# Context, Wo, w1 and w2 taken in transposed layout, and Wkq folded from the unlevelled Wq

### What is the reference?

```python
h = layernorm(x)
q = h @ Wq.T + bq;  k = ctx @ Wk.T + bk;  v = ctx @ Wv.T + bv
s = (q @ k.T) / sqrt(256)              # 2048 x 1601
s = keep_top_32_of_each_row(s)         # the rest is -inf
x = x + (softmax(s) @ v) @ Wo.T + bo
h = layernorm(x)
h = gelu(bitlinear(h, w1, b1))         # w1: 1024 x 256, ternary weights, int8-like activations
x = x + bitlinear(h, w2, b2)           # w2: 256 x 1024
```

### Which lines change?

The host hands over the context, Wo, w1 and w2 transposed. The turns of the context and of Wo on TensorE, with their evictions, and the two DMA transposes of w1 and w2 are gone; the high and low parts of the context are made from the loaded tile in the four key chunks, in place of seven blocks of 256 rows. Wkq is folded from Wq as it was loaded; the shift of Wq's rows goes through a small product with Wk of its own (the function fold_query_shift), and is added as a bias when Wkq is split. The levelled Wq, which the key bias still takes, is a copy, made after the low part of Wkq. TensorE's warming work becomes 7 products of ones in place of 22 turns of the identity. The loads are in another order: the context in four chunks, x, Wv and Wo between them. The remaining order of the engines is kept, but for one eviction of values that now comes ahead of two of weights.

```diff
-WARM = 22
...
+WARM = 7
...
-    ctx_rows = ctx.rearrange("a s d -> (a s) d")
+    ctx_cols = ctxT.rearrange("(c p) s -> p c s", p=P)
...
-        ctx_in = [sem(f"ctx_in_{k}") for k in range(len(CTX_PARTS) + 1)]
...
+        ctx_in = [sem(f"ctx_in_{c}") for c in range(SC)]
...
@@ -267,19 +266,10 @@
                     ins = pe.transpose(bank[0:src.shape[1], at:at + rows], src, ident[0:rows, 0:rows])
                 full(ins, job)
 
-            def turn_context(k):
-
-                pe.wait_ge(ctx_in[sum(hi <= 2 * k for _, hi in CTX_PARTS)], 16)
-                blocks = []
-                for b in range(2 * k, min(2 * k + 2, SB)):
-                    rows = P if b < SB - 1 else S_LAST
-                    blocks += [(ctx_sb[0:rows, b, c * P:(c + 1) * P], c * D + (b - 2 * k) * P) for c in range(DC)]
-                turn_blocks(("ctx", k), EARLY, blocks)
-
             def fold_queries():
 
+                pe.wait_ge(wq_in, 16)
                 pe.wait_ge(wk_in, 16)
-                pe.wait_ge(wq_step, 3 + DC)
                 bank = fill("wkq", EARLY)
                 for j in range(DC):
                     for o in range(DC):
@@ -287,6 +277,17 @@
                                         W_rows["q"][:, o, :], start=(o == 0), stop=(o == DC - 1))
                 full(ins, "wkq")
 
+            def fold_query_shift():
+
+                pe.wait_ge(wk_in, 16)
+                pe.wait_ge(wq_step, 3)
+                bank = fill("shift", EARLY)
+                for j in range(DC):
+                    for o in range(DC):
+                        ins = pe.matmul(bank[:, j:j + 1], W_rows["k"][:, o, j * P:(j + 1) * P], wq_shift[:, o:o + 1],
+                                        start=(o == 0), stop=(o == DC - 1))
+                full(ins, "shift")
+
             def fold_key_bias():
 
                 pe.wait_ge(wq_step, 3 + DC)
@@ -294,7 +295,7 @@
                 bank = fill("k_bias", EARLY)
                 for j in range(DC):
                     for o in range(DC):
-                        ins = pe.matmul(bank[:, j:j + 1], W_rows["q"][:, o, j * P:(j + 1) * P], bk_col[:, o:o + 1],
+                        ins = pe.matmul(bank[:, j:j + 1], wq_level[:, o, j * P:(j + 1) * P], bk_col[:, o:o + 1],
                                         start=(o == 0), stop=(o == DC - 1))
                 full(ins, "k_bias")
 
@@ -306,7 +307,7 @@
                 if (c, o) == (0, 0):
                     pe.wait_ge(edge_ready, 2)
                     wait_drained(pe, "wkq")
-                wait_drained(pe, ("ctx", ctx_blocks(c) - 1))
+                pe.wait_ge(ctx_low_ready, c + 1)
                 bank = fill(("k", c, o), EARLY)
                 full(product_of_parts(
                     bank[:, 0:n], [(wkq_high[:, j, ws], wkq_low[:, j, ws], ctx_high[:, j, cols], ctx_low[:, j, cols])
@@ -314,6 +315,8 @@
 
             def turn_queries(j):
 
+                if j == 0:
+                    pe.wait_ge(ident_ready, 2)
                 pe.wait_ge(xn_ready, (j + 1) * 2)
                 turn_blocks(("q", j), EARLY if j < 2 else TURN, [(xn[:, u, c * P:(c + 1) * P], c * D + u * P)
                                                                  for c in range(DC) for u in range(2)])
...
@@ -335,15 +338,9 @@
                     score[c][:, 0:n], [(q_high[:, k, qs], q_low[:, k, qs], k_high[:, k, cols], k_low[:, k, cols])
                                        for k in range(DC)]).then_inc(s_ready, 1)
 
-            def turn_wo():
+            def fold_values():
 
                 pe.wait_ge(wvo_in, 32)
-                turn_blocks("wo", EARLY, [(W_rows["o"][:, o, c * P:(c + 1) * P], c * D + o * P)
-                                          for c in range(DC) for o in range(DC)])
-
-            def fold_values():
-
-                wait_drained(pe, "wo")
                 bank = fill("wvo", EARLY)
                 for i in range(DC):
                     for c in range(DC):
@@ -353,7 +350,7 @@
 
             def fold_value_bias():
 
-                wait_drained(pe, "wo")
+                pe.wait_ge(wvo_in, 32)
                 bank = fill("bvo", EARLY)
...
 
                 wait_drained(pe, "wvo")
+                pe.wait_ge(ctx_low_ready, chunk_of(min((2 * k + 2) * P, S) - 1) + 1)
...
-                    ins = pe.matmul(bank[:, 0:D], y2T[:, u, b, :], w2T[:, :, b, :],
+                    ins = pe.matmul(bank[:, 0:D], y2T[:, u, b, :], w2T[:, b, :],
                                     start=(b == 0), stop=(b == FB - 1))
                 full(ins, ("out", t))
 
             def warm():
 
-                pe.wait_ge(ident_ready, 2)
+                pe.wait_ge(ones_ready, 1)
                 for _ in range(WARM):
-                    pe.transpose(score[0][:, 0:P], ident[:, :], ident[:, :])
+                    pe.matmul(score[0][:, 0:P], ones[:, :], ones[:, :], start=True, stop=True)
 
             warm()
-            turn_context(0)
             fold_queries()
-            turn_context(1)
+            fold_query_shift()
             fold_key_bias()
-            turn_context(2)
-            turn_context(3)
             project_keys(0, 0)
-            turn_context(4)
             project_keys(0, 1)
             project_keys(1, 0)
-            turn_context(5)
-            turn_wo()
             project_keys(1, 1)
-            turn_context(6)
...
@@ -760,8 +751,10 @@
 
         @block.sync
         def _(sp):
-            def w_load(n, W, s):
-                sp.dma_start(W_rows[n][:, :, :], W.rearrange("(c p) d -> p c d", p=P)).then_inc(s, 16)
+            def load_context(c):
+
+                at, n = CHUNKS[c]
...
 
-            def turn_ffn_weights(k):
-
-                sp.wait_ge(weights_lowered, k + 1)
-                if k == 0:
-                    sp.dma_start_transpose(w1T[:, :, :, :].rearrange("p b c n -> p (b c) n"),
-                                           y2[:, :, :].rearrange("p a b -> p (a b)")).then_inc(weights_turned[0], 16)
-                else:
-                    sp.dma_start_transpose(w2T[:, :, :, :].rearrange("p c b n -> p (c b) n"),
-                                           o_sb[:, :, :].rearrange("p a b -> p (a b)").bitcast(BF16)).then_inc(weights_turned[1], 16)
-
             def turn_y2(t):
...
-            for k, (lo, hi) in enumerate(CTX_PARTS):
-                sp.dma_start(ctx_sb[:, lo:hi, :],
-                             ctx_rows[lo * P:hi * P, :].rearrange("(p b) d -> p b d", p=P)).then_inc(ctx_in[k], 16)
-            sp.dma_start(ctx_sb[0:S_LAST, SB - 1, :], ctx_rows[(SB - 1) * P:S, :]).then_inc(ctx_in[len(CTX_PARTS)], 16)
+            load_context(0)
             load_x(0)
-            w_load("v", Wv, wvo_in)
-            w_load("o", Wo, wvo_in)
-            sp.dma_start(w1_sb[:, :, :], w1.rearrange("(b p) d -> p b d", p=P)).then_inc(wff_in, 16)
-            sp.dma_start(w2_sb[:, :, :], w2.rearrange("(c p) f -> p c f", p=P)).then_inc(wff_in, 16)
+            load_context(1)
+            sp.dma_start(W_rows["v"][:, :, :], Wv.rearrange("(p c) d -> p c d", c=DC)).then_inc(wvo_in, 16)
+            sp.dma_start(wo_T[:, :, :], WoT.rearrange("(p c) d -> p c d", c=DC)).then_inc(wvo_in, 16)
+            load_context(2)
+            load_context(3)
+            sp.dma_start(w1_sb[:, :, :], w1T_in.rearrange("(c p) f -> p c f", p=P)).then_inc(wff_in, 16)
+            sp.dma_start(w2_sb[:, :, :], w2T_in.rearrange("(b p) d -> p b d", p=P)).then_inc(wff_in, 16)
             load_residual(0)
             load_x(1)
             load_residual(1)
...
@@ -929,12 +908,13 @@
             def spread_value_bias():
 
                 pool.wait_ge(bv_in, 16)
+                pool.wait_ge(ones_ready, 1)
                 for c in range(DC):
                     pool.tensor_scalar(bv_bc[:, c, :], ones[:, :], bv_col[:, c:c + 1], None, ALU.mult).then_inc(bv_spread, 1)
...
@@ -1209,17 +1189,19 @@
             def take_folded_queries():
 
                 wait_full(act, "wkq")
-                act.activation(wkq_high[:, :, :], two_parts("wkq"), ACT.Identity).then_inc(wkq_high_ready, 1)
+                act.wait_ge(wk_shift_ready, 1)
+                for j in range(DC):
+                    act.activation(wkq_high[:, j, :], bank("wkq")[:, j * D:(j + 1) * D], ACT.Identity,
+                                   bias=wk_shift[:, j:j + 1]).then_inc(wkq_high_ready, 1)
 
             def take_key_bias():
                 take("k_bias", k_bias[:, :], bank("k_bias")[:, 0:DC])
 
-            def take_context(k):
-
-                at = 2 * k * P
-                n = min(2 * P, S - at)
-                wait_full(act, ("ctx", k))
-                act.activation(ctx_high[:, :, at:at + n], two_parts(("ctx", k), n), ACT.Identity).then_inc(ctx_high_ready, 1)
+            def round_context(c):
+
+                at, n = CHUNKS[c]
+                act.wait_ge(ctx_in[c], 16)
+                act.activation(ctx_high[:, :, at:at + n], ctx_sb[:, :, at:at + n], ACT.Identity).then_inc(ctx_high_ready, 1)
...
@@ -1249,9 +1233,6 @@
```

(134 more changed lines are left out.)

### What did one profiled run look like?

One profiled execution on the slowest core, in us unless ns is written; L12 is line 12 of the kernel. 1 busy time (PEld: TensorE's weight loads), 2 busy tenths in 40 slices (PEclk: granted clock), 3 DMA queues, 4 the chain that ended last, 5 costly groups with the idle time before them and its releaser, 6 DMA issues.

```text
span 274.6 us, 5389 instructions
## 1 busy us (share of the span) xinstructions
PE 260.8 (95%) x1527; PEld 228.5 (83%) x1527; DVE 225.6 (82%) x978; ACT 214.0 (78%) x323; POOL 147.3 (54%) x229
## 2 busy tenths in 40 slices
PE   7999998999999999999999999998999999997975
PEld 7999998978879897898698878896989887876853
DVE  3653896888949978989888998987798979899695
ACT  2559497673459978999799979995999769959683
POOL 3066768111488428867860588359722894172320
PEclk9999999999999999999999999999999999999999
DMA  6991104410000104122300340033004010321011
GB/s 200 337 362 52 55 2 78 93 25 19 22 21 0 38 4 80 37 60 57 76 23 0 76 97 2 2 81 76 0 2 77 21 41 20 63 72 42 0 38 38
DMA packets 29436, 16.42 MB, mean 60 GB/s; under 512 B 20445, under 2 KB 28190, under 8 KB 29406
## 3 DMA queue, kind: packets, MB, share of 16 engines
q1 hardware_dynamic: 28702, 15.02, 21.0%
q0 software_dynamic: 272, 0.79, 1.0%
q10 hardware_dynamic: 432, 0.26, 0.3%
HBM read 9.77 MB, written 2.10 MB: 43 GB/s over the span
## 4 chain that ended last, share of the span: by engine, by line
PE 38%; DVE 30%; POOL 10%; issue 8%; ACT 7%; DMA 3%; DVEq 2%; SPq 0%; POOLq 0%; ACTq 0%
PE bank L400 13%; PE score L259 11%; DVE cand L1743 8%; PE bank L267 6%; DVE e_all L1778 5%; DVE best L1753 3%; DMA ctx_sb<-in_ctx 3%; PE bank L431 2%; DVE cand L1764 2%; PE bank L455 2%; PE bank L259 2%; POOL row L985 2%; DVEq L1798 2%; ACT g L1336 2%; POOL row L989 1%
## 5 line engine op out<-in xcount | busy, mean ns | idle before, releaser
L400 PE MATMUL bank<-vo,pT 128*128 128x257 f32 (+1 forms) x416 | 96.5, 380 | 0.5 <-ACT pT L1301 0.5
L400 PEld LDWEIGHTS bank<-vo,pT 128*128 128x128 f32 (+1 forms) x416 | 76.4, 190 | 10.9 <-ACT pT L1301 0.9
L1743 DVE MAX8 cand<-s_sb 128x8 f32<-128x50 f32 (+1 forms) x512 | 61.7, 201 | 9.9 <-ACT s_sb L1250 7.3
L259 PE MATMUL score<-k_high,q_low 128*128 128x400 f32 (+1 forms) x128 | 50.1, 391 | 0.4 <-POOL q_low L926 0.2
L259 PE MATMUL score<-k_low,q_high 128*128 128x400 f32 (+1 forms) x128 | 44.3, 346 | 0.0
L259 PE MATMUL score<-k_high,q_high 128*128 128x400 f32 (+1 forms) x128 | 44.0, 344 | 0.0
L1301 ACT ACTIVATE pT<-bank 128x512 f32<-128x512 f32 x64 | 31.4, 514 | 6.5 <-PE bank L267 6.3
L1250 ACT ACTIVATE s_sb<-score 128x400 f32<-128x400 f32 x64 | 30.9, 504 | 6.6 <-PE score L259 3.5
L267 PE MATMUL bank<-ident,e_all 128*128 128x128 f32 (+1 forms) x208 | 30.8, 274 | 3.9 <-ACT pT L1301 1.8
L1031 POOL TENSOR_TENSOR g<-g,b_bc 128x512 f32<-128x512 f32 x24 | 31.2, 1316 | 4.4 <-ACT g L1326 4.3
L1778 DVE SCALAR_TENSOR_TENSOR e_all<-s_sb,best,e_all 128x1601 f32<-128x1601 f32 x16 | 31.6, 1977 | 0.9 <-ACT e_all L1293 0.9
(11 more groups left out here) (162 smaller groups left out, 505.8 us busy)
## 6 DMA issues: line engine op xcount, KB each, us to landing
x_in<-in_x SPq DMA_DIRECT2D x16, 128.0 KB, 2.4
w_sb<-in_L_ffn_w SPq DMA_DIRECT2D x2, 1024.0 KB, 10.7
x_res<-in_x SPq DMA_DIRECT2D x16, 128.0 KB, 2.2
out<-o_sb SPq DMA_DIRECT2D x16, 128.0 KB, 2.0
ctx_sb<-in_ctx SPq DMA_DIRECT2D x2, 512.0 KB, 7.7
ctx_sb<-in_ctx SPq DMA_DIRECT2D x2, 256.0 KB, 4.2
b_bc<-in_L_ffn_b POOLq DMA_DIRECT2D x1, 512.0 KB, 3.6
w_q<-in_L_xattn_Wq SPq DMA_DIRECT2D x1, 256.0 KB, 3.0
```

Source lines behind the costliest of these rows:

```text
L259: ins = pe.matmul(out, a, b, start=(i == 0), stop=(i == len(steps) - 1))
L400: ins = pe.matmul(bank[:, 0:DV], pT[0:n, t % 2, b * P:(b + 1) * P], vo[0:n, b, :], start=(b == 0), stop=(b == SB - 1))
L1743: ins = dve.max(cand[:, t % 2, k:CAND:PIECES], s_sb[:, t % 2, k * PIECE:end])
```

### What were the times without the change?

| what | before |
|---|---|
| time, median of 3 | 277.74 us |
| profiled execution, span | 274.6 us |
| TensorE busy | 260.8 us (95%) |
| VectorE busy | 225.6 us (82%) |
| ScalarE busy | 214.0 us (78%) |
| GpSimd busy | 147.3 us (54%) |
| chain that ended last | TensorE 38%, VectorE 30%, GpSimd 10%, issue 8%, ScalarE 7%, DMA 3% |
| Wk: issued at, median time to landing | 1.15 us, 3.6 us |
| Wq: issued at, median time to landing | 0.73 us, 3.0 us |

### What happened to the run time?

Change in run time: +1.1%.

The changed kernel takes 280.71 us (median of four runs, 279.18 to 281.78). The ratio to the kernel before, from runs side by side, is 1.0112, with a 95% interval of 1.0064 to 1.0159: slower by about 3.1 us. The forecast was 278.1 us with a range up to 280.6. Medians in this document are over all executions; the ratios leave out executions more than 1.5% above the fastest of the same kernel.

What follows compares the result with a forecast made beforehand. The steady part was taken as bound by TensorE, VectorE close behind. Minus 1.5 plus 1.1 us in the opening gave 277.3 us; slow fold and first keys gave 279.8; between them 278.1 us was likeliest, range 276.0 to 280.6.

Steps and rivals of the forecast that it cites:

- That the opening alone counts: Steady part keeps its order, bound by TensorE; only when the opening hands over, at the third key chunk's start, counts.
- That the levelling delays the first key product: In the opening, VectorE levels Wq last, the key bias waits, and the first key product starts at 11.4 us, not 10.36.
- "Minus 1.5 plus 1.1 leaves a gain of 0.4 us": Opening to third key chunk: context and Wo turns going save 1.5 us, later first key product costs 1.1; 277.3 us.
- The slower pace of TensorE: Opening: whole fold and first keys run at slower pace, about 2.5 us over the sum, 279.8 us; slower by over 0.5%: 0.33.

### Why was the prediction wrong: the first keys release more than the keys?

The forecast was 278.1 us, about no change; 280.71 was measured, just outside its range. The main cause of the loss is the order of VectorE's list, kept from the kernel before while the arrivals changed: two steps stand too late in it. The statistics of the first x tiles stand behind the low part of the first keys, and the first keys are now split 3.3 us later (15.07 us instead of 11.81). GpSimd needs the statistics for its normalisation, and bv_bc, the value bias spread over the partitions, comes behind that; so TensorE waits 1.70 us for bv_bc and starts on the value bias at 22.38 us instead of 18.28. And the levelling of Wq stands behind the low part of Wkq, so that TensorE waits 2.70 us for it ahead of the key bias and its clock falls. With the statistics moved ahead of the low part of the second context chunk, and the levelling moved ahead of the step that takes over the product of the row shifts with Wk, nothing else altered, the kernel took 276.89 us, 0.9972 of the kernel before (0.9952 to 0.9991), against 1.0112 for the change as it was. With the statistics alone moved the ratio was 1.0046, with bv_bc alone put ahead of the normalisation on GpSimd 1.0058, and with the levelling alone moved 1.0081.

- **That the opening alone counts** was right in the main. The third key chunk, at which the prediction takes the opening to hand over, starts 4.17 us late, 3.3 us of it last to the end, and the busy sums of the engines stay within 1.3 us of those before. But the steady part is not quite as it was: behind that point the profiled executions took 253.3 to 254.5 us in the changed kernel and its six variants, and 255.1 in the kernel before. No run looks into that.
- **That the levelling delays the first key product** was right, with a size too small: forecast at 11.4 us instead of 10.36, measured 12.62. The fold took 2.58 us, not 1.89, and the key bias 1.87, not 0.95, both at a slower pace of TensorE: the key bias at a granted clock of 0.50, the fold at 1.00. Why the fold was slow at that clock no run shows; the same fold took 1.96 to 2.40 us in the five variants that have it. Moving the levelling alone put the first key product at 10.07 us, and still left the kernel at 1.0081.
- **"Minus 1.5 plus 1.1 leaves a gain of 0.4 us"** is the step that failed: the turns of the context and of Wo that go, against the later first key product. It followed TensorE from the first key product to the third chunk and took all other inputs as ready. Two things went otherwise. The value bias waited 1.70 us for GpSimd, a term that the sum left out without looking at GpSimd; in the kernel before GpSimd had bv_bc at 17.80 us and TensorE took it at 18.28, which left half a microsecond. And the turns that went, 1.5 us, were given back by key products at half the pace: from the first of them to the fold of the values 6.16 us passed, where it had been 6.14 with the turns.
- **The slower pace of TensorE** was named as the strongest way to a slower kernel, at 279.8 us, and the trace has it: a granted clock of 0.50 from about 9.5 to 16.3 us. The Trainium skill, "TensorE: Matmul & The Clock Gate", Part 1, says that the slow clock is the default and that activity lifts it; the fall within the idle stretch agrees. By itself it was not what set the time. With filling products that kept the clock at 1.00 through the key products the kernel took 280.94 us, no less: TensorE waited 3.94 us for bv_bc in place of 1.70, and the clock fell at the end of that wait instead, so this run only moved the slow spell. With the levelling alone moved, an execution at a mean clock of 1.000 took 280.09 us, and four at 0.987 to 0.994 took 279.42 to 280.68. Once the wait for bv_bc is away it may come into the time: with only the statistics moved, eight executions at a mean clock of 0.988 took 278.0 to 279.9 us, and two at 0.993 and 0.994 took 276.3 and 276.6. But this compares executions and not an edit, and with both moves they spread from 274.9 to 277.7 us at one mean clock, so its price stays open. That the 279.8 us of this way come within 1 us of the measured time is in part luck, as its terms have the slow fold and the slow keys but not the wait for GpSimd.
- **What the sum had no view of** is ScalarE. It now rounds context chunks straight from the load, and two of them stand ahead of the first keys. The fourth chunk, issued behind Wv and Wo, lands at 13.6 us, so the first keys are not split before 14.3 us in the changed kernel or in any of its six variants. That is close to the 15.07 us of the changed kernel, so an earlier TensorE alone bought almost nothing: with Wkq folded from the levelled Wq as before, and the first key product at 9.19 us, the kernel still took 281.08 us.
- **A smaller term**: the low part of the context now takes both its inputs from SBUF, where the loads land, while before one came from PSUM, where TensorE's products land. While it runs, GpSimd's first small operation takes 0.74 us instead of 0.19 and the two xn operations 1.71 instead of 1.09, about 1.2 us of the chain. The Trainium skill, "SBUF — State Buffer", section "Who interferes with whom", says that a VectorE instruction with two SBUF inputs contends with a GpSimd instruction that reads SBUF. The trace agrees: where the two do not overlap, in the kernel with both moves, the small operation takes 0.19 us again; and in the kernel before both run at 0.19 and 1.09 us beside a low part with one input from PSUM.

What is shown is that together the two moves on VectorE undo the loss, that the early statistics are worth 1.1% beside the early levelling (1.0081 to 0.9972), and the early levelling 0.7% beside the early statistics (1.0046 to 0.9972). Each alone is not clearly set apart from the changed kernel by its interval. That ScalarE's wait for the context sets the floor for the first keys is read from the traces; no run took it away. How the loss divides between the wait for GpSimd and the clock stays open too.

### What carries over to other kernels?

When a step goes or comes from an in-order engine's list, look at what stands behind it in every list, and not only at the engine that the step was on: here a statistic for another purpose stood behind the first keys and fed a chain of 4.9 us on GpSimd. Before summing durations, list for the next point on the path all of its inputs with the slack that each had; an input with half a microsecond of slack becomes the path when its producer moves by three. Where two waits end close together, lifting one may show little, as moving the levelling alone did here, and a null result clears neither.

### What did the runs show of the hardware?

The fall of TensorE's clock did not follow the length of the idle time alone. After the same wait of 1.33 us before the first key product, the clock stayed at 1.00 in the profiled run with the levelling of Wq alone moved up, and fell to 0.50 at about 11.5 us, when TensorE had been at work again since 10.01 us, in the one with the statistics moved up as well. A wait of 1.70 us in the changed kernel left it at 1.00. And after the idle time of 2.70 us it fell at about 9.5 us, inside the idle time, in the changed kernel, but only at about 12.6 us, 1.9 us after the work had begun again, in the one with the value bias spread first on GpSimd.
